# Perceiver block on one core: attention blocks of four heads by one key tile, first loads by quarters, split second biases

## The chip, the cores and the metric

One core of one Trainium2 chip. The metric is the device time of one launch in microseconds (us), as the median of several runs; the kernel before takes 550.61 us.

## The reference, cut to what matters

```python
# x: (2, 128, 512), ctx: (2, 2048, 512); D = 512, 16 heads of 32
x = x + cross_attention(layernorm(x), ctx, mask)   # softmax(q k^T + mask) v, then @ wo.T + bo
x = x + causal_self_attention(layernorm(x))        # softmax(q k^T * scale) v, then @ Wo.T + bo
xt = layernorm(x).reshape(256, 512)
scores = softmax(xt @ gate_w.T)                    # 8 experts, the two best keep their weight
combine = sum(one_hot(top_idx) * weights)
y = sum over e: combine[:, e] * ((silu(xt @ w1[e] + b1[e]) * (xt @ w3[e] + b3[e])) @ w2[e] + b2[e])
z = (silu(xt @ sw1 + sb1) * (xt @ sw3 + sb3)) @ sw2 + sb2
out = x + y + z
```

## The kernel before

The cross attention runs in four stages (two batches by two halves of the heads, eight heads each). A stage projects keys (K) and values (V) of 2048 context rows in eight chunks; each operand is split into a high and a low part, so that a product is three matmuls. It then makes the scores (S) of 16 units (8 heads by 2 halves of the keys), their maxima on DVE and their exponentials (E) on ACT, transposes the probabilities in 32 steps (A), copies each step out of PSUM on ACT or DVE, and multiplies by the values (O). A step is two heads by two key tiles, and the sums of even and odd key tiles land in different rows of the bank O; at the end of a stage they are scaled by the broadcast factors (rb, normalise), added, and folded together by a matmul with a constant. The causal self attention and nine experts (eight and the shared one) follow. Every engine follows the same list, `order(s)`, in program order, and waits on semaphores.

Of the kernel before, what the change touches and what calls it, by code (L numbers as in the profile page):

```python
# [31 lines left out]
P = 128  # L32
# [19 lines left out]
PAIRS = HS // 2  # L52
STAGE_STEPS = PAIRS * KT // 2
# [6 lines left out]
BSTEPS = 4  # L60
GSTEPS = PAIRS * BSTEPS
GROUPS = STAGE_STEPS // GSTEPS

SCORES_AT = {8: 9, 11: 10, 17: 12, 19: 13, 23: 15}
SCORES_BEHIND = {7: 11, 15: 14}
EXPS_AT = {5: (8,), 11: (9, 10), 13: (11,), 19: (12, 13), 21: (14,), 27: (15,)}
# [4 lines left out]
FACTORS_AT = {26: (0,), 27: (1, 2, 3), 28: (4, 5, 6, 7, 8)}  # L73
# [3 lines left out]
PTS = 2 * HPC  # L77
PB = 12
RUN = 8
KROWS = 3 * HD + 1  # L80
WARM = 11
# [4 lines left out]
GATE_STEPS = 3 + 6 * B  # L86
FC = 4


def perceiver_kernel(nc, x, ctxT, mask, xwT, xbias, awT, abias, rowbias, gateT,  # L90
# [8 lines left out]
    with ctx:  # L99
# [23 lines left out]
        fold = sb("fold", [P, 2, P])  # L123
# [19 lines left out]
        pt = sb("pt", [P, PB // BSTEPS, BSTEPS, BANK], F32, att)  # L143
# [7 lines left out]
        oraw = sb("oraw", [P, 2, PAIRS, T], F32, att)  # L151
# [6 lines left out]
        def pt_of(g):  # L158

            return pt[:, g % PB // BSTEPS, g % BSTEPS, :]  # L160

        fac_rep = prob[:, 0, 0:2 * UNITS * HD].rearrange("p (a i l d) -> p a i l d", a=PAIRS, i=2, l=2)

# [24 lines left out]
        b2s = sb("b2s", [NE, D], F32, late)  # L188
# [15 lines left out]
        combT = sb("combT", [NE, TOK], F32, late)  # L204
# [49 lines left out]

        s_mm, nmx_made, exp_done = sem("s_mm"), sem("nmx_made"), sem("exp_done")
# [4 lines left out]
        o_normed, o_summed, fold_made, fold_mm, a_done = (  # L260
            sem(n) for n in ("o_normed", "o_summed", "fold_made", "fold_mm", "a_done"))
# [13 lines left out]
            sem(n) for n in ("gate_mm", "gate_step", "gate_exp", "combT_mm", "combT_out", "b2_mm", "acc_step"))  # L275
        eraw_in = [sem(f"eraw_in_{n}") for n in ("w1", "w3", "w2")]
# [13 lines left out]
        def order(s):  # L290
            ends = [("rb", s), ("normalise", s), ("oproj", 0), ("fold", s)]

            if s == 0:

                out = [("K", 0), ("V", 0), ("x", 0), ("K", 1), ("q", 0), ("K", 2), ("q", 1), ("split_q", 0), ("split_q", 1),
                       ("V", 1), ("load_q", 0)]
# [4 lines left out]
            out += [("K", 3), ("V", 2), ("K", 4), ("V", 3), ("S", 0), ("E", 0), ("K", 5), ("S", 1), ("E", 1),  # L301
# [3 lines left out]
            for g in range(BSTEPS, STAGE_STEPS):  # L305
# [6 lines left out]
                if (g - BSTEPS) % RUN == RUN - 1:  # L312
                    for n in range(g - BSTEPS - RUN + 1, g - BSTEPS + 1):
                        out += [("O", n)]
                        out += [("S", SCORES_BEHIND[n])] if n in SCORES_BEHIND else []
            out += [("O", g) for g in range(STAGE_STEPS - RUN, STAGE_STEPS)]
# [14 lines left out]
        def block_of(g):  # L331
            block = g // BSTEPS
            return block % PAIRS, block // PAIRS, g % BSTEPS

# [4 lines left out]
        def opens_third(g):  # L339

            mine = BY_ACT if g in BY_ACT else BY_DVE
            return g == min(n for n in mine if n // BSTEPS == g // BSTEPS)
# [46 lines left out]

        def up_bank(f):  # L390

            return TP[:, f, :] if f < 3 else O[:, :]
# [5 lines left out]
        def _(sp):  # L398
            def first():
                sp.dma_start(mask_u, mask).then_inc(mask_in, 16)  # L400
                sp.dma_start(craw[:, 0], ctxT[0, 0]).then_inc(craw_in[0], 16)
# [27 lines left out]
            def stage(s):  # L429
# [5 lines left out]
                for what, n in order(s):  # L435
                    if what == "K" and n % 2:
                        stack_keys(s, n)
                        if s == 0 and n == 1:
                            store_queries()
# [18 lines left out]
            sp.dma_start(b2s[:, :], eb2).then_inc(ffn_small_in, 16)  # L458
# [10 lines left out]
            for b in range(B):  # L469
                sp.wait_ge(acc_step, B * NE + b + 1)  # L470
                sp.dma_start(out[b], x1[:, b, :]).then_inc(out_stored, 16)
            sp.wait_ge(out_stored, 16 * B)
# [3 lines left out]
        def _(pool):  # L476
# [22 lines left out]
            def mask_row():  # L499
                pool.wait_ge(mask_made, 1)  # L500
                nc.gpsimd.tensor_scalar(mask_nan[:, 0:1], mask_nan[:, 0:1], -3.0e38, 10.0, ALU.mult, ALU.mult).then_inc(mask_made, 1)
# [17 lines left out]
            def factors(s, n):  # L519
# [11 lines left out]
                elif n >= 5:  # L531
                    o, i = (n - 5) // 2, (n - 5) % 2
                    pool.wait_ge(fac_step, 5 * s + 5)
                    pool.wait_ge(t_mm, s * STAGE_STEPS + (PAIRS + 1) * BSTEPS)
                    nc.gpsimd.tensor_tensor(
                        fac_rep[:, 2 * o:2 * o + 2, i, :, :],
                        fac[:, o, i, :].rearrange("p (a l) -> p a l", l=2).unsqueeze(3).to_broadcast([P, 2, 2, 2 * HD]),
                        nmin[:, o, :].rearrange("p (a l) -> p a l", l=2).unsqueeze(3).to_broadcast([P, 2, 2, 2 * HD]),
                        ALU.mult).then_inc(fac_made, 1)
# [8 lines left out]
            def folding():  # L548
                nc.gpsimd.memset(fold[:, :, :], 0.0).then_inc(fold_made, 1)
                pool.wait_ge(fold_made, 1)  # L550
                pool.wait_ge(consts, 3)
                for q in range(HPC):
                    rows = slice(q * HD, (q + 1) * HD)
                    for n in range(2):
                        at = n * 2 * HD + q // 2 * HD
                        nc.gpsimd.tensor_copy(fold[rows, n, at:at + HD], ident[rows, rows]).then_inc(fold_made, 1)
                pool.wait_ge(fold_made, 1 + 2 * HPC)

            constants()
            folding()  # L560
# [6 lines left out]
            pool.wait_ge(v_mm, STAGES * NCH)  # L567
            nc.gpsimd.memset(causal[:, :], 0.0).then_inc(consts, 1)
# [8 lines left out]
            for n in range(B * HPC):  # L577
                pool.wait_ge(ss_rd, n + 1)
                nc.gpsimd.tensor_tensor(sc_s[:, n], sc_s[:, n], srd[:, n, :].unsqueeze(2).to_broadcast([P, IC, T]),
                                        ALU.mult).then_inc(ss_normed, 1)  # L580


        @block.tensor
        def _(pe):
# [72 lines left out]
            def project_v(s, c):  # L657
# [5 lines left out]
                if c == 1 and s > 0:  # L663
                    pe.wait_ge(o_out, s * GROUPS)
# [7 lines left out]
            def scores(s, u):  # L672
# [11 lines left out]
                if u == 1:  # L684
                    if s == 0:
                        pe.wait_ge(q_made, 2)
                    else:
                        pe.wait_ge(a_done, OC * s)
# [12 lines left out]
            def fold_outputs(s):  # L701
                pe.wait_ge(fold_made, 1 + 2 * HPC)
                pe.wait_ge(o_summed, s + 1)
                for n in range(2):
                    mm = nc.tensor.matmul(S[:, 2, 0:OC * T].rearrange("p (o t) -> p o t", o=OC), fold[:, n, :],
                                          oraw[:, 0, :, :].rearrange("p (o n) t -> p n o t", n=2)[:, n],
                                          start=(n == 0), stop=(n == 1))
                mm.then_inc(fold_mm, 1)

            def transposes(s, g):  # L710
                p, half, j = block_of(g)
                if j == 0:
                    pe.wait_ge(exp_done, UNITS * s + HS * half + 2 * p + 2)
                if g >= TB:
                    wait_pt(pe, s, g - TB)
                elif g < 2:
                    pe.wait_ge(k_out, s * NCH + NCH - 1 + g)
                else:
                    pe.wait_ge(v_out, (s + 1) * NCH - 1)
                for k in range(2):  # L720
                    for hl in range(2):
                        keys = slice((2 * j + k) * P, (2 * j + k + 1) * P)
                        mm = nc.tensor.transpose(TP[:, g % TB, (2 * k + hl) * P:(2 * k + hl + 1) * P],  # L723
                                                 home(2 * p + hl)[:, keys], ident[:, :])
                mm.then_inc(t_mm, 1)

            def times_v(s, g):
                p, half, j = block_of(g)
# [3 lines left out]
                elif g % GSTEPS == 0:  # L732
                    pe.wait_ge(o_out, s * GROUPS + g // GSTEPS)
                for k in range(2):
                    kt = half * KT // 2 + 2 * j + k
                    for hl in range(2):
                        rows, at = slice((2 * hl + k) * HD, (2 * hl + k + 1) * HD), (2 * k + hl) * P
                        mm = nc.tensor.matmul(O[rows, p * T:(p + 1) * T], v[:, kt, 2 * p + hl, :], pt_of(g)[:, at:at + P],  # L738
                                              start=(j == 0), stop=(j == BSTEPS - 1))
                mm.then_inc(pv_mm, 1)  # L740

            def broadcast_factors(s):
                pe.wait_ge(fac_made, 4 * (s + 1))
                for p in range(PAIRS):
                    for i in range(2):
                        mm = nc.tensor.transpose(S[:, i, p * T:(p + 1) * T],
                                                 fac_rep[:, p, i, :, :].rearrange("p l d -> p (l d)"), ident[:, :])
                mm.then_inc(rb_mm, 1)

            def stage(s):  # L750
                for what, n in order(s):
# [12 lines left out]
                    elif what == "fold":  # L764
# [819 lines left out]
```

## Time and profile before

| what | us |
|---|---|
| median of 3 runs (lowest, highest) | 550.61 (550.54, 551.63) |
| the profiled execution's own time | 551.54 |
| its span in the trace | 549.7 |
| PE busy in the span | 536.1 (98%) |
| DVE busy | 349.4 (64%) |
| ACT busy | 270.0 (49%) |
| POOL busy | 86.4 (16%) |

The mean granted TensorE clock was 0.997 of full speed. The chain of work that ended last is 82% PE, 7% DVE, 4% DMA and 3% ACT. A time of one instruction is from its start to its end; matmuls are pipelined, so a run of them takes less than the sum.

### The profile page before, as it was taken

What the parts mean: (1) busy time and instruction counts of PE and PEld (TensorE: products, weight loads), DVE (VectorE), ACT (ScalarE), POOL (GpSimd) and SP (SyncE); (2) the same over time, 40 slices, a digit from 0 to 9 for tenths busy, and PEclk for the clock granted to TensorE, in tenths of its full rate; (3) what the DMA queues carried; (4) which work ended last, traced back from release to release, by engine and by line L of the source; (5) the groups of instructions that cost most, each with busy time, mean ns of one, the idle gap of its engine ahead of it and who ended that gap; (6) DMA issues with size and microseconds to landing.
All of it is one profiled execution on the core that took longest, in us unless ns stands there. A gap on an engine that the chain in (4) does not pass through costs nothing.

```text
span 549.7 us, 11726 instructions
## 1 busy us (share of the span) xinstructions
PE 536.1 (98%) x4790; PEld 489.1 (89%) x4790; DVE 349.4 (64%) x517; ACT 270.0 (49%) x475; POOL 86.4 (16%) x91
## 2 busy tenths in 40 slices
PE   7999899999999999999999999999999999999997
PEld 6999888999989999989999885885989999999996
DVE  7645767456774557673667676567758667666643
ACT  3215578123686124693135783663653654545521
POOL 4400561000742001822000002132000000000000
PEclk8999999999999999999999999999999999999999
DMA  8689933297922497721577893120434654655201
GB/s 307 185 252 238 223 96 107 79 231 190 230 80 74 129 251 185 178 87 47 130 183 149 227 410 155 46 109 1 163 145 153 221 170 152 224 173 209 76 1 38
DMA packets 34633, 86.64 MB, mean 158 GB/s; under 512 B 5373, under 2 KB 12541, under 8 KB 30344
## 3 DMA queue, kind: packets, MB, share of 16 engines
q1 hardware_dynamic: 25322, 66.18, 40.7%
q10 hardware_dynamic: 9264, 19.79, 11.8%
q8 instruction: 34, 0.56, 0.4%
q14 instruction: 13, 0.11, 0.1%
HBM read 59.20 MB, written 1.59 MB: 111 GB/s over the span
## 4 chain that ended last, share of the span: by engine, by line
PE 82%; DVE 7%; DMA 4%; ACT 3%; issue 2%; SPq 1%; ACTq 1%; DVEq 0%
PE TP L591 29%; PE O L591 11%; PE TP L723 10%; PE S L591 9%; PE O L738 5%; PE S L697 4%; PE TP L597 3%; PE S L597 3%; DVE nmx L1274 2%; ACT c_hi L1026 1%; PE S L874 1%; PE O L597 1%; SPq L421 1%; DMA craw<-ctxT 1%; DMA wraw<-xwT 1%
## 5 line engine op out<-in xcount | busy, mean ns | idle before, releaser
L1072 ACT ACTIVATE prob<-S,nmx 128x1024 f32<-128x1024 f32 x64 | 71.8, 1122 | 41.1 <-DVE nmx L1274 41.1
L1274 DVE TENSOR_REDUCE nmx<-S 128x1 f32<-128x1024 f32 x64 | 78.0, 1219 | 19.7 <-PE S L697 19.1
L591 PE MATMUL TP<-c_hi,w_hi 128*128 128x256 f32 x256 | 75.2, 294 | 4.8 <-DVE c_lo L1229 2.5
L591 PE MATMUL TP<-c_lo,w_hi 128*128 128x256 f32 x256 | 73.0, 285 | 0.0
L591 PE MATMUL TP<-c_hi,w_lo 128*128 128x256 f32 x256 | 72.9, 285 | 0.0
L723 PE MATMUL TP<-ident,prob 128*128 128x128 f32 x512 | 63.6, 274 | 0.7 <-ACT pt L1058 0.7
L723 PEld LDWEIGHTS TP<-ident,prob 128*128 128x128 f32 x512 | 57.1, 140 | 7.5 <-ACT pt L1058 0.9
L1386 DVE TENSOR_TENSOR e_lo<-eraw,e_hi 128x2048 fp32r<-128x2048 f32 x27 | 61.7, 2284 | 3.3 <-ACT e_hi L1124 3.2
L591 PE MATMUL TP<-x_hi,e_hi 128*128 128x256 f32 x208 | 58.7, 282 | 0.0
L591 PE MATMUL TP<-x_lo,e_hi 128*128 128x256 f32 x208 | 58.6, 282 | 0.0
L591 PE MATMUL TP<-x_hi,e_lo 128*128 128x256 f32 x208 | 58.5, 281 | 0.0
L591 PEld LDWEIGHTS TP<-c_hi,w_hi 128*128 128x128 f32 x256 | 49.4, 193 | 8.5 <-DVE c_lo L1235 4.0
L1235 DVE TENSOR_TENSOR c_lo<-craw,c_hi 128x1024 fp32r<-128x1024 f32 x19 | 23.3, 1225 | 50.9 <-ACT c_hi L1026 50.9
L1124 ACT CAST e_hi<-eraw 128x2048 fp32r<-128x2048 f32 x27 | 51.3, 1907 | 5.3 <-PE S L591 5.2
L1058 ACT COPY pt<-TP 128x512 f32<-128x512 f32 x76 | 41.9, 590 | 16.7 <-PE TP L723 15.7
L591 PEld LDWEIGHTS TP<-c_lo,w_hi 128*128 128x128 f32 x256 | 49.6, 194 | 0.5
L591 PEld LDWEIGHTS TP<-c_hi,w_lo 128*128 128x128 f32 x256 | 49.6, 194 | 0.0
L697 PE MATMUL S<-kst,qst 97*128 97x512 f32 x128 | 43.5, 421 | 0.0
L1320 DVE COPY pt<-TP 128x512 f32<-128x512 f32 x52 | 34.1, 685 | 13.8 <-PE TP L723 12.7
L1301 DVE TENSOR_SCALAR pt<-TP,bias_x 128x256 fp32r<-128x256 f32 x64 | 27.9, 477 | 19.0 <-PE TP L591 18.9
L591 PEld LDWEIGHTS TP<-x_lo,e_hi 128*128 128x128 f32 x208 | 39.5, 190 | 0.4
L591 PEld LDWEIGHTS TP<-x_hi,e_hi 128*128 128x128 f32 x208 | 39.4, 190 | 0.3
(191 smaller groups left out, 1212.1 us busy)
## 6 DMA issues: line engine op xcount, KB each, us to landing
eraw<-w SPq DMA_DIRECT2D x27, 1024.0 KB, 4.8
kst<-pt SPq DMA_DIRECT2D x192, 128.0 KB, 3.8
craw<-ctxT ACTq DMA_DIRECT2D x29, 512.0 KB, 4.0
wraw<-xwT ACTq DMA_DIRECT2D x8, 512.0 KB, 5.5
craw<-ctxT SPq DMA_DIRECT2D x3, 512.0 KB, 8.4
qst<-q_parts SPq DMA_DIRECT2D x18, 64.0 KB, 2.4
prob<-xwT SPq DMA_DIRECT2D x1, 1024.0 KB, 9.2
q_parts<-prob SPq DMA_DIRECT2D x2, 512.0 KB, 3.5
```

The costliest lines, as they stand in the source:

```text
L591: mm = nc.tensor.matmul(out_ap, l, r, start=(ic == 0 and n == 0), stop=(ic == IC - 1 and n == 2))
L597: mm = nc.tensor.matmul(out_ap, a(ic), b(ic), start=(ic == 0), stop=(ic == IC - 1))
L697: mm = nc.tensor.matmul(S[:, 2 * (u % 2) + n, :], qst[0:KROWS, h // HPC, h % HPC, :], kst[0:KROWS, h // HPC, h % HPC, keys], start=True, s ...
L723: mm = nc.tensor.transpose(TP[:, g % TB, (2 * k + hl) * P:(2 * k + hl + 1) * P], home(2 * p + hl)[:, keys], ident[:, :])
L738: mm = nc.tensor.matmul(O[rows, p * T:(p + 1) * T], v[:, kt, 2 * p + hl, :], pt_of(g)[:, at:at + P], start=(j == 0), stop=(j == BSTEPS - 1))
L1058: nc.scalar.copy(pt_of(g), TP[:, g % TB, :]).then_inc(pt_out[0], 1)
L1072: nc.scalar.activation(home(h), S[:, 2 * (u % 2):2 * (u % 2) + 2, :].rearrange("p n k -> p (n k)"), ACT.Exp, bias=nmx[one], accum_out=den[ ...
L1124: nc.scalar.copy(e_hi(slot)[:, k], eraw[:, k]).then_inc(e_hi_made, 1)
L1274: nc.vector.tensor_reduce(nmx[:, h // HPC, half, h % HPC:h % HPC + 1], S[:, 2 * (u % 2):2 * (u % 2) + 2, :].rearrange("p n k -> p (n k)"), ...
L1301: i = nc.vector.tensor_scalar(part[0][:, o].bitcast(F32R), TP[:, n % 2, o * CK:(o + 1) * CK], bias_x[:, 1, oc:oc + 1], None, ALU.add)
L1320: nc.vector.tensor_copy(pt_of(g), TP[:, g % TB, :]).then_inc(pt_out[1], 1)
L1386: nc.vector.tensor_tensor(e_lo(slot)[:, k], eraw[:, k], f32(e_hi(slot)[:, k]), ALU.subtract).then_inc(e_made, 1)
```

## The change

A step of the attention becomes four heads by one key tile. The four heads of a step fill the four groups of rows of O, and the two halves of the keys lie beside each other in its columns, with one copy out of O for each stage. The normalisation scales 512 columns, adds the halves and the bias in one operation, and the fold with its constant goes. Eight steps A, before four, now stand ahead of the score unit 8 and among the V projections; the thirds of `pt` are used in the order 0, 2, 1. The first context chunk is loaded in four pieces and the first key weights in two; ACT instead of DVE makes the high part of these weights, and the value weights move to the SP queue. The second biases are split into three groups of rows, so that their matmul is one in fp32r; the rows are prepared on POOL. The last half of the last expert's output is made, added and stored in two pieces.

```diff
-BSTEPS = 4
-GSTEPS = PAIRS * BSTEPS
+BSTEPS = KT // 2
-BY_ACT = (0, 2, 4, 5, 9, 10, 11, 12, 13, 17, 18, 19, 20, 21, 24, 25, 27, 28, 30)
+BY_ACT = (0, 1, 4, 6, 10, 11, 13, 14, 18, 19, 20, 23, 25, 27, 28, 30)
-RUN = 8
+THIRD = 4
-WARM = 11
+WARM = 8
...
-            return pt[:, g % PB // BSTEPS, g % BSTEPS, :]
+            return pt[:, (0, 2, 1)[g % PB // THIRD], g % THIRD, :]
...
# order(s), the stages after the first
-                       ("V", 1), ("fold", s - 1)]
...
-                    ("V", 5), ("C", 0), ("S", 5), ("E", 5), ("V", 6), ("C", 1), ("A", 0), ("A", 1), ("S", 6),
-                    ("A", 2), ("A", 3), ("E", 6), ("S", 7), ("E", 7), ("V", 7), ("W", 1), ("C", 2), ("S", 8)]
+                        ("V", 5), ("C", 0), ("S", 5), ("A", 0), ("A", 1), ("A", 2), ("A", 3), ("E", 5), ("S", 6), ("V", 6), ("C", 1),
+                        ("E", 6), ("A", 4), ("A", 5), ("A", 6), ("A", 7), ("S", 7), ("S", 8), ("E", 7), ("V", 7), ("W", 1), ("C", 2),
+                        ("E", 8)]
...
# order(0)
+                        ("K", 6), ("S", 2), ("E", 2), ("K", 7), ("S", 3), ("E", 3), ("W", 0), ("V", 5), ("C", 0), ("S", 4),
+                        ("A", 0), ("A", 1), ("A", 2), ("A", 3), ("E", 4), ("S", 5), ("V", 6), ("C", 1), ("E", 5),
+                        ("A", 4), ("A", 5), ("A", 6), ("A", 7), ("S", 6), ("S", 7), ("E", 6), ("V", 7), ("E", 7), ("W", 1), ("C", 2),
+                        ("S", 8), ("E", 8)]
...
# SP, first loads
-                sp.dma_start(craw[:, 0], ctxT[0, 0]).then_inc(craw_in[0], 16)
+                for ic in range(IC):
+                    sp.dma_start(craw[:, 0, ic], ctxT[0, 0][:, ic]).then_inc(first_craw_in[ic], 16)
+                sp.dma_start(wraw[:, 1], xwT[2][:, :, 0:HW]).then_inc(wraw_in[1], 16)
...
# ACT, first loads and splits
+            def load_first_keys():
+                for half in range(2):
+                    parts = slice(2 * half, 2 * half + 2)
+                    act.dma_start(wraw[:, 0, parts], xwT[1][:, parts, 0:HW]).then_inc(first_wraw_in[half], 16)
...
                 for ic in range(IC):
+                    act.wait_ge(first_craw_in[ic], 16)
                     nc.scalar.copy(c_hi[:, 0, ic], craw[:, 0, ic]).then_inc(first_c, 1)
+                    if ic % 2 == 0:
+                        act.wait_ge(first_wraw_in[ic // 2], 16)
+                    nc.scalar.copy(w_hi[:, 0, ic], wraw[:, 0, ic]).then_inc(first_w, 1)
...
# POOL, second biases
+            pool.wait_ge(gate_step, GATE_STEPS)
+            for part in (0, 2):
+                nc.gpsimd.tensor_copy(combp[:, :, part * HD:part * HD + NE], comb[:, :, :]).then_inc(comb_split, 1)
+            pool.wait_ge(comb_split, 2)
+            nc.gpsimd.tensor_tensor(combp[:, :, HD:HD + NE], comb[:, :, :], f32(combp[:, :, 0:NE]), ALU.subtract).then_inc(comb_split, 1)
...
# PE
             def project_v(s, c):
...
+                if c == NCH - 2:
+                    wait_pt(pe, s, 2)
...
-            def fold_outputs(s):
-                pe.wait_ge(fold_made, 1 + 2 * HPC)
-                pe.wait_ge(o_summed, s + 1)
...
             def transposes(s, g):
...
+                elif g in (2, 5):
+
+                    pe.wait_ge(v_out, s * NCH + (5 if g == 2 else 7))
+                for hl in range(HPC):
+                    mm = nc.tensor.transpose(TP[:, g % TB, hl * P:(hl + 1) * P], home(HPC * o + hl)[:, j * P:(j + 1) * P], ident[:, :])
...
             def times_v(s, g):
...
+                for hl in range(HPC):
+                    mm = nc.tensor.matmul(O[hl * HD:(hl + 1) * HD, (half * OC + o) * T:(half * OC + o + 1) * T],
+                                          v[:, half * BSTEPS + j, HPC * o + hl, :], pt_of(g)[:, hl * P:(hl + 1) * P],
+                                          start=(j == 0), stop=(j == BSTEPS - 1))
...
             def broadcast_factors(s):
-                for p in range(PAIRS):
-                    for i in range(2):
-                        mm = nc.tensor.transpose(S[:, i, p * T:(p + 1) * T],
-                                                 fac_rep[:, p, i, :, :].rearrange("p l d -> p (l d)"), ident[:, :])
+                for i in range(2):
+                    for o in range(OC):
+                        mm = nc.tensor.transpose(S[:, 0, (i * OC + o) * T:(i * OC + o + 1) * T],
+                                                 fac_rep[:, i, o, :, :].rearrange("p l d -> p (l d)"), ident[:, :])
...
-                    mm = nc.tensor.matmul(S[:, B + b, :], combT[:, b * T:(b + 1) * T], b2s[:, :], start=True, stop=True)
+                    mm = nc.tensor.matmul(S[:, B + b, :], combT[:, b * T:(b + 1) * T], b2p[:, :], start=True, stop=True)
...
# the last expert, second batch: two halves of 256 columns
+                    for bank, cols in down_parts(e, slot, b):
...
# DVE, normalise
-                nc.vector.tensor_tensor(oraw[:, 0, :, :], oraw[:, 0, :, :], oraw[:, 1, :, :], ALU.add).then_inc(o_summed, 1)
...
+                    nc.vector.scalar_tensor_tensor(aT[:, oc, b * T:(b + 1) * T], oraw[:, 0, o, :], bias_x[:, 2, oc:oc + 1],
+                                                   oraw[:, 1, o, :], ALU.add, ALU.add).then_inc(a_done, 1)
```

## Rows read from the trace of the kernel before

**Rows 1.** The chain that ended last, 0 to 24 us: start us, us, what.

```profile
0.75 5.45 DMA wraw<-xwT
...
11.28 6.00 PE TP L591 x39
...
21.03 3.02 PE S L597 x14
```

**Rows 2.** Instructions by shape, PE: busy us, mean ns, then idle time before.

```profile
L746 PE MATMUL S<-ident,prob 128*128 128x128 f32 x32 | 4.2, 274 | 0.0
L705 PE MATMUL S<-oraw,fold 128*128 128x256 f32 x16 | 4.1, 379 | 0.0
...
L926 PE MATMUL S<-b2s,combT 9*128 9x512 f32 x4 | 2.0, 613 | 0.0
```

**Rows 3.** The same view, ACT, exponentials and copies of probabilities.

```profile
L1072 ACT ACTIVATE prob<-S,nmx 128x1024 f32<-128x1024 f32 x64 | 71.8, 1122 | 41.1 <-DVE nmx L1274 41.1
...
L1058 ACT COPY pt<-TP 128x512 f32<-128x512 f32 x76 | 41.9, 590 | 16.7 <-PE TP L723 15.7
```

More of the change, by code:

```diff
@@ L51 @@
 KT = S2 // P
-PAIRS = HS // 2
-STAGE_STEPS = PAIRS * KT // 2
+STAGE_STEPS = OC * KT
 UNITS = 2 * HS
-BSTEPS = 4
-GSTEPS = PAIRS * BSTEPS
[L62 to L68, printed above, removed]
-BY_ACT = (0, 2, 4, 5, 9, 10, 11, 12, 13, 17, 18, 19, 20, 21, 24, 25, 27, 28, 30)
+BSTEPS = KT // 2
+SCORES_AT = {9: 9, 11: 10, 12: 12, 17: 13, 19: 14}
+SCORES_BEHIND = {5: 11, 15: 15}
+EXPS_AT = {11: (9, 10), 12: (11,), 14: (12,), 19: (13, 14), 20: (15,)}
+BY_ACT = (0, 1, 4, 6, 10, 11, 13, 14, 18, 19, 20, 23, 25, 27, 28, 30)
 BY_DVE = tuple(g for g in range(STAGE_STEPS) if g not in BY_ACT)
-FACTORS_AT = {26: (0,), 27: (1, 2, 3), 28: (4, 5, 6, 7, 8)}
+FACTORS_AT = {21: (0,), 22: (1, 2, 3), 24: (4, 5, 6, 7, 8)}
 LOAD_C_AT = {8: 3, 14: 4, 20: 5}
@@ L86 @@
 GATE_STEPS = 3 + 6 * B
+KG = 3 * HD
 FC = 4
@@ L122, in perceiver_kernel @@
         spare = sb("spare", [P, 3])
-        fold = sb("fold", [P, 2, P])
         proj = ExitStack()
@@ L142, in perceiver_kernel @@
         v = sb("v", [P, KT, HS, HD], F32, att)
-        pt = sb("pt", [P, PB // BSTEPS, BSTEPS, BANK], F32, att)
+        pt = sb("pt", [P, PB // THIRD, THIRD, BANK], F32, att)
         nmx = sb("nmx", [P, OC, 2, HPC], F32, att)
@@ L149, in perceiver_kernel @@
         dsum = sb("dsum", [P, OC, HPC], F32, att)
-        oraw = sb("oraw", [P, 2, PAIRS, T], F32, att)
+        oraw = sb("oraw", [P, 2, OC, T], F32, att)
         prob = sb("prob", [P, 4, S2], F32, att)
@@ L187, in perceiver_kernel @@
         ebs = sb("ebs", [P, 2, NE, FC], F32, late)
-        b2s = sb("b2s", [NE, D], F32, late)
+        b2s = sb("b2s", [KG, D], F32, late)
+        b2p = sb("b2p", [KG, D], F32R, late)
+        combp = sb("combp", [P, B, KG], F32R, late)
         causal = sb("causal", [P, T], F32, late)
@@ L203, in perceiver_kernel @@
         comb = sb("comb", [P, B, NE], F32, late)
-        combT = sb("combT", [NE, TOK], F32, late)
+        combT = sb("combT", [KG, TOK], F32R, late)
         self_ = ExitStack()
@@ L253, in perceiver_kernel @@
         first_c, first_w, first_rest = sem("first_c"), sem("first_w"), sem("first_rest")
+        first_craw_in = [sem(f"first_craw_in_{ic}") for ic in range(IC - 1)] + [craw_in[0]]
+        first_wraw_in = [sem("first_wraw_in"), wraw_in[0]]
         s_mm, nmx_made, exp_done = sem("s_mm"), sem("nmx_made"), sem("exp_done")
@@ L259, in perceiver_kernel @@
         fac_step, fac_exp, fac_made, rb_mm = sem("fac_step"), sem("fac_exp"), sem("fac_made"), sem("rb_mm")
-        o_normed, o_summed, fold_made, fold_mm, a_done = (
-            sem(n) for n in ("o_normed", "o_summed", "fold_made", "fold_mm", "a_done"))
+        o_normed, a_done = sem("o_normed"), sem("a_done")
         late_w = [sem(f"late_w{i}") for i in range(5)]
@@ L275, in perceiver_kernel @@
             sem(n) for n in ("gate_mm", "gate_step", "gate_exp", "combT_mm", "combT_out", "b2_mm", "acc_step"))
+        b2_in, parts_zero, b2_split, comb_split = (sem(n) for n in ("b2_in", "parts_zero", "b2_split", "comb_split"))
         eraw_in = [sem(f"eraw_in_{n}") for n in ("w1", "w3", "w2")]
@@ L290, in order @@
         def order(s):
-            ends = [("rb", s), ("normalise", s), ("oproj", 0), ("fold", s)]
+            ends = [("rb", s), ("normalise", s), ("oproj", 0)]
             if s == 0:
-                out = [("K", 0), ("V", 0), ("x", 0), ("K", 1), ("q", 0), ("K", 2), ("q", 1), ("split_q", 0), ("split_q", 1),
+                out = [("K", 0), ("V", 0), ("x", 0), ("K", 1), ("q", 0), ("split_q", 0), ("q", 1), ("split_q", 1), ("K", 2),
                        ("V", 1), ("load_q", 0)]
@@ L299, in order @@
                 out = [("K", 0), ("V", 0), ("rb", s - 1), ("normalise", s - 1), ("K", 1), ("K", 2),
-                       ("V", 1), ("fold", s - 1)]
-            out += [("K", 3), ("V", 2), ("K", 4), ("V", 3), ("S", 0), ("E", 0), ("K", 5), ("S", 1), ("E", 1),
[3 rows of a table removed]
+                       ("V", 1)]
+            if s == 0:
+                out += [("K", 3), ("V", 2), ("K", 4), ("V", 3), ("K", 5), ("S", 0), ("E", 0), ("V", 4), ("S", 1), ("E", 1),
[4 rows of a table added]
+            else:
+                out += [("K", 3), ("V", 2), ("K", 4), ("V", 3), ("S", 0), ("E", 0), ("K", 5), ("S", 1), ("E", 1),
[4 rows of a table added]
             for g in range(BSTEPS, STAGE_STEPS):
@@ L311, in order @@
                     out += [("load", LOAD_C_AT[g])]
-                if (g - BSTEPS) % RUN == RUN - 1:
-                    for n in range(g - BSTEPS - RUN + 1, g - BSTEPS + 1):
+                if g % BSTEPS == THIRD - 1:
+                    for n in range(g - THIRD - BSTEPS + 1, g - THIRD + 1):
                         out += [("O", n)]
                         out += [("S", SCORES_BEHIND[n])] if n in SCORES_BEHIND else []
-            out += [("O", g) for g in range(STAGE_STEPS - RUN, STAGE_STEPS)]
+            out += [("O", g) for g in range(STAGE_STEPS - BSTEPS, STAGE_STEPS)]
             return out + (ends if s + 1 == STAGES else [])
@@ L332, in block_of @@
             block = g // BSTEPS
-            return block % PAIRS, block // PAIRS, g % BSTEPS
+            return block % OC, block // OC, g % BSTEPS
         def wait_pt(eng, s, g):
@@ L341, in opens_third @@
             mine = BY_ACT if g in BY_ACT else BY_DVE
-            return g == min(n for n in mine if n // BSTEPS == g // BSTEPS)
+            return g == min(n for n in mine if n // THIRD == g // THIRD)
         def home(h):
@@ L388, in self_bank, with down_parts @@
             return TP[:, bank, :] if bank < 3 else O[:, :]
+        def down_parts(e, slot, b):
+            if isinstance(e, int) and e == NE - 1 and b == B - 1:
+                return [(2 * slot + b + 2 * n, slice(n * D // 2, (n + 1) * D // 2)) for n in range(2)]
+            return [(2 * slot + b, slice(0, D))]
         def up_bank(f):
@@ L437, in stage @@
                         stack_keys(s, n)
-                        if s == 0 and n == 1:
-                            store_queries()
+                    elif what == "q" and n == 1:
+                        store_queries()
             first()
@@ L457, in _ @@
             sp.dma_start(ebs[:, :, :, :], eb).then_inc(ffn_small_in, 16)
-            sp.dma_start(b2s[:, :], eb2).then_inc(ffn_small_in, 16)
+            sp.wait_ge(parts_zero, 1)
+            for part in range(3):
+                sp.dma_start(b2s[part * HD:part * HD + NE, :], eb2).then_inc(b2_in, 16)
             sp.wait_ge(s_mm, STAGES * UNITS)
@@ L469, in _ @@
             for b in range(B):
-                sp.wait_ge(acc_step, B * NE + b + 1)
-                sp.dma_start(out[b], x1[:, b, :]).then_inc(out_stored, 16)
-            sp.wait_ge(out_stored, 16 * B)
+                for n, (_bank, cols) in enumerate(down_parts(NE - 1, 0, b)):
+                    sp.wait_ge(acc_step, B * NE + b + n + 1)
+                    sp.dma_start(out[b][:, cols], x1[:, b, cols]).then_inc(out_stored, 16)
+            sp.wait_ge(out_stored, 16 * (B + 1))
         @block.gpsimd
@@ L500, in mask_row @@
                 pool.wait_ge(mask_made, 1)
+                pool.wait_ge(w_made, 1)
                 nc.gpsimd.tensor_scalar(mask_nan[:, 0:1], mask_nan[:, 0:1], -3.0e38, 10.0, ALU.mult, ALU.mult).then_inc(mask_made, 1)
@@ L533, in factors @@
                     pool.wait_ge(fac_step, 5 * s + 5)
[L534 to L539, printed above, removed]
+                    pool.wait_ge(t_mm, s * STAGE_STEPS + (OC + 1) * BSTEPS)
+                    nc.gpsimd.tensor_tensor(fac_rep[:, i, o, :, :], fac[:, o, i, :].unsqueeze(2).to_broadcast([P, HPC, HD]),
+                                            nmin[:, o, :].unsqueeze(2).to_broadcast([P, HPC, HD]), ALU.mult).then_inc(fac_made, 1)
             def constants():
@@ L546, in constants @@
                                         base=0, pattern=[[-1, P]], channel_multiplier=1).then_inc(consts, 1)
[L548 to L557, printed above, removed]
             constants()
-            folding()
             mask_row()
@@ L567, in _ @@
             pool.wait_ge(v_mm, STAGES * NCH)
+            nc.gpsimd.memset(b2s[:, :], 0.0).then_inc(parts_zero, 1)
             nc.gpsimd.memset(causal[:, :], 0.0).then_inc(consts, 1)
@@ L580, in _ @@
                                         ALU.mult).then_inc(ss_normed, 1)
+            pool.wait_ge(b2_in, 48)
+            nc.gpsimd.tensor_copy(b2p[:, :], b2s[:, :]).then_inc(b2_split, 1)
+            pool.wait_ge(b2_split, 1)
+            third = slice(2 * HD, KG)
+            nc.gpsimd.tensor_tensor(b2p[third, :], b2s[third, :], f32(b2p[third, :]), ALU.subtract).then_inc(b2_split, 1)
+            pool.wait_ge(b2_split, 2)
+            nc.gpsimd.memset(f32(combp[:, :, :]), 0.0).then_inc(parts_zero, 1)
+            pool.wait_ge(parts_zero, 2)
+            pool.wait_ge(gate_step, GATE_STEPS)
[3 more added lines that the diff above has]
+            nc.gpsimd.tensor_tensor(combp[:, :, HD:HD + NE], comb[:, :, :], f32(combp[:, :, 0:NE]), ALU.subtract).then_inc(comb_split, 1)
         @block.tensor
@@ L699, in scores @@
                 mm.then_inc(s_mm, 1)
-            def fold_outputs(s):
-                pe.wait_ge(fold_made, 1 + 2 * HPC)
-                pe.wait_ge(o_summed, s + 1)
[L704 to L708, printed above, removed]
             def transposes(s, g):
-                p, half, j = block_of(g)
+                o, half, j = block_of(g)
                 if j == 0:
-                    pe.wait_ge(exp_done, UNITS * s + HS * half + 2 * p + 2)
+                    pe.wait_ge(exp_done, UNITS * s + HS * half + (o + 1) * HPC)
                 if g >= TB:
                     wait_pt(pe, s, g - TB)
-                elif g < 2:
+                if g < 2:
                     pe.wait_ge(k_out, s * NCH + NCH - 1 + g)
[L718 to L724, printed above, removed]
+                elif g in (2, 5):
+                    pe.wait_ge(v_out, s * NCH + (5 if g == 2 else 7))
+                for hl in range(HPC):
+                    mm = nc.tensor.transpose(TP[:, g % TB, hl * P:(hl + 1) * P], home(HPC * o + hl)[:, j * P:(j + 1) * P], ident[:, :])
                 mm.then_inc(t_mm, 1)
             def times_v(s, g):
-                p, half, j = block_of(g)
+                o, half, j = block_of(g)
                 wait_pt(pe, s, g)
@@ L731, in times_v @@
                     pe.wait_ge(v_out, (s + 1) * NCH)
[L732 to L739, printed above, removed]
+                for hl in range(HPC):
+                    mm = nc.tensor.matmul(O[hl * HD:(hl + 1) * HD, (half * OC + o) * T:(half * OC + o + 1) * T],
+                                          v[:, half * BSTEPS + j, HPC * o + hl, :], pt_of(g)[:, hl * P:(hl + 1) * P],
+                                          start=(j == 0), stop=(j == BSTEPS - 1))
                 mm.then_inc(pv_mm, 1)
@@ L763, in stage @@
                         broadcast_factors(n)
-                    elif what == "fold":
-                        fold_outputs(n)
                     elif what == "oproj":
@@ L909, in gate @@
             def gate():
-                pe.wait_ge(ffn_small_in, 48)
+                pe.wait_ge(ffn_small_in, 32)
                 pe.wait_ge(xT_out, 3 * B)
@@ L916, in weights_transposed @@
             def weights_transposed():
-                pe.wait_ge(gate_step, GATE_STEPS)
+                pe.wait_ge(comb_split, 3)
                 for b in range(B):
-                    mm = nc.tensor.transpose(S[0:NE, 0, b * T:(b + 1) * T], comb[:, b, :], ident[:, :])
+                    mm = nc.tensor.transpose(S[0:KG, 0, b * T:(b + 1) * T], f32(combp[:, b, :]), ident[:, :])
                 mm.then_inc(combT_mm, 1)
@@ L975, in down @@
                 for b in range(B):
-                    mm = products(S[:, 2 * slot + b, :],
-                                  lambda ic: (g_hi[:, slot, ic, b * T:(b + 1) * T], g_lo[:, slot, ic, b * T:(b + 1) * T]),
-                                  lambda ic: (e_hi(slot)[:, 2, ic, :], e_lo(slot)[:, 2, ic, :]),
-                                  *([inner_ready] if b == 0 else []))
-                    mm.then_inc(y_mm, 1)
+                    for bank, cols in down_parts(e, slot, b):
+                        mm = products(S[:, bank, cols],
+                                      lambda ic: (g_hi[:, slot, ic, b * T:(b + 1) * T], g_lo[:, slot, ic, b * T:(b + 1) * T]),
+                                      lambda ic: (e_hi(slot)[:, 2, ic, cols], e_lo(slot)[:, 2, ic, cols]),
+                                      *([inner_ready] if b == 0 else []))
+                        mm.then_inc(y_mm, 1)
             def expert(e, slot, first_one, last_one):
@@ L990, in expert @@
                         gate()
-                    if f == 2 and first_one:
+                    if f == 3 and first_one:
                         weights_transposed()
@@ L1028, in first, with outputs_out @@
             def first():
-                load_w(0)
+                load_first_keys()
                 act.wait_ge(consts, 2)
                 nc.scalar.activation(std[:, 0:1], epsc[:, 0:1], ACT.Sqrt)
-                act.wait_ge(craw_in[0], 16)
                 for ic in range(IC):
+                    act.wait_ge(first_craw_in[ic], 16)
                     nc.scalar.copy(c_hi[:, 0, ic], craw[:, 0, ic]).then_inc(first_c, 1)
+                    if ic % 2 == 0:
+                        act.wait_ge(first_wraw_in[ic // 2], 16)
+                    nc.scalar.copy(w_hi[:, 0, ic], wraw[:, 0, ic]).then_inc(first_w, 1)
                 split_w()
+                ln_sqrt(0, 0)
                 split_c(0, 1)
-                for b in range(B):
-                    ln_sqrt(0, b)
+                ln_sqrt(0, 1)
                 split_c(0, 2)
-            def outputs_out(s, n):
-                act.wait_ge(pv_mm, s * STAGE_STEPS + (n + 1) * GSTEPS)
-                if n == 0 and s > 0:
-                    act.wait_ge(fold_mm, s)
-                nc.scalar.copy(oraw[:, n, :, :].rearrange("p a t -> p (a t)"), O[:, :]).then_inc(o_out, 1)
+            def outputs_out(s):
+                act.wait_ge(pv_mm, (s + 1) * STAGE_STEPS)
+                if s > 0:
+                    act.wait_ge(a_done, OC * s)
+                nc.scalar.copy(oraw[:, :, :, :].rearrange("p i o t -> p (i o t)"), O[:, :]).then_inc(o_out, 1)
             def probabilities_out(s, g):
                 act.wait_ge(t_mm, s * STAGE_STEPS + g + 1)
-                if g < 2 * BSTEPS and opens_third(g):
+                if g < PB and (0, 2, 1)[g // THIRD] < 2 and opens_third(g):
                     for k in range(HPC):
-                        act.wait_ge(k_stacked[k][g // BSTEPS], KST * 2 * (s + 1))
-                if 2 * BSTEPS <= g < PB and s > 0:
+                        act.wait_ge(k_stacked[k][(0, 2, 1)[g // THIRD]], KST * 2 * (s + 1))
+                if THIRD <= g < 2 * THIRD and s > 0:
                     act.wait_ge(pv_mm, s * STAGE_STEPS)
@@ L1068, in exps @@
                         act.wait_ge(rb_mm, s)
-                if half == 1 and h % 2 == 0:
-                    act.wait_ge(t_mm, s * STAGE_STEPS + (h // 2 + 1) * BSTEPS)
+                if half == 1 and h % HPC == 0:
+                    act.wait_ge(t_mm, s * STAGE_STEPS + (h // HPC + 1) * BSTEPS)
                 one = (slice(None), h // HPC, half, slice(h % HPC, h % HPC + 1))
@@ L1083, in stage @@
                             load_c(s + 1, n + CS - NCH)
-                        if n == 1 and not last:
+                        if n == (5 if s == 0 else 1) and not last:
                             load_w(s + 1)
@@ L1096, in stage @@
                         probabilities_out(s, n)
-                    elif what == "O" and n % GSTEPS == GSTEPS - 1:
-                        outputs_out(s, n // GSTEPS)
+                    elif what == "O" and n == STAGE_STEPS - 1:
+                        outputs_out(s)
                     elif what == "F" and n == 1:
@@ L1223, in first_quarter @@
             def first_quarter(ic):
-                nc.vector.tensor_copy(w_hi[:, 0, ic], wraw[:, 0, ic]).then_inc(first_w, 1)
+                dve.wait_ge(first_c, ic + 1)
+                nc.vector.tensor_tensor(c_lo[:, 0, ic], craw[:, 0, ic], f32(c_hi[:, 0, ic]), ALU.subtract).then_inc(
+                    first_rest if ic < IC - 1 else c_made[0], 1)
                 dve.wait_ge(first_w, ic + 1)
@@ L1312, in probabilities_out @@
                 dve.wait_ge(t_mm, s * STAGE_STEPS + g + 1)
-                if g < 2 * BSTEPS and opens_third(g):
+                if g < PB and (0, 2, 1)[g // THIRD] < 2 and opens_third(g):
                     for k in range(HPC):
-                        dve.wait_ge(k_stacked[k][g // BSTEPS], KST * 2 * (s + 1))
-                if 2 * BSTEPS <= g < PB and s > 0:
+                        dve.wait_ge(k_stacked[k][(0, 2, 1)[g // THIRD]], KST * 2 * (s + 1))
+                if THIRD <= g < 2 * THIRD and s > 0:
                     dve.wait_ge(pv_mm, s * STAGE_STEPS)
@@ L1324, in normalise @@
                 dve.wait_ge(rb_mm, s + 1)
-                dve.wait_ge(o_out, (s + 1) * GROUPS)
-                nc.vector.tensor_tensor(oraw[:, :, :, :].rearrange("p i a t -> p (i a t)"),
-                                        S[:, 0:2, :].rearrange("p n k -> p (n k)"),
-                                        oraw[:, :, :, :].rearrange("p i a t -> p (i a t)"), ALU.mult).then_inc(o_normed, 1)
+                dve.wait_ge(o_out, s + 1)
+                nc.vector.tensor_tensor(oraw[:, :, :, :].rearrange("p i o t -> p (i o t)"), S[:, 0, :],
+                                        oraw[:, :, :, :].rearrange("p i o t -> p (i o t)"), ALU.mult).then_inc(o_normed, 1)
                 dve.wait_ge(o_normed, s + 1)
-                if s > 0:
-                    dve.wait_ge(fold_mm, s)
-                nc.vector.tensor_tensor(oraw[:, 0, :, :], oraw[:, 0, :, :], oraw[:, 1, :, :], ALU.add).then_inc(o_summed, 1)
-            def folded_out(s):
                 half, b = s % 2, s // 2
-                dve.wait_ge(fold_mm, s + 1)
                 for o in range(OC):
                     oc = half * OC + o
-                    nc.vector.tensor_scalar(aT[:, oc, b * T:(b + 1) * T], S[:, 2, o * T:(o + 1) * T],
-                                            bias_x[:, 2, oc:oc + 1], None, ALU.add).then_inc(a_done, 1)
+                    nc.vector.scalar_tensor_tensor(aT[:, oc, b * T:(b + 1) * T], oraw[:, 0, o, :], bias_x[:, 2, oc:oc + 1],
+                                                   oraw[:, 1, o, :], ALU.add, ALU.add).then_inc(a_done, 1)
             def stage(s):
@@ L1362, in stage @@
                         normalise(n)
-                    elif what == "fold":
-                        folded_out(n)
                     elif what == "x":
@@ L1507, in add_expert @@
                 for b in range(B):
-                    dve.wait_ge(y_mm, B * e + b + 1)
                     dve.wait_ge(acc_step, B * (e + 1))
-                    nc.vector.scalar_tensor_tensor(x1[:, b, :], S[:, 2 * slot + b, :], comb[:, b, bass.ds(e, 1)],
-                                                   x1[:, b, :], ALU.mult, ALU.add).then_inc(acc_step, 1)
+                    for n, (bank, cols) in enumerate(down_parts(e, slot, b)):
+                        dve.wait_ge(y_mm, B * e + b + n + 1)
+                        nc.vector.scalar_tensor_tensor(x1[:, b, cols], S[:, bank, cols], comb[:, b, bass.ds(e, 1)],
+                                                       x1[:, b, cols], ALU.mult, ALU.add).then_inc(acc_step, 1)
             def expert(e, slot, first_one, last_one):
```

16 lines of the change are left out of this document (5 added, 11 removed), and 2 rows, old and new, of the table out.

## The prediction

> PE bounds the kernel: it is busy for 98% of the span and almost never waits after the start, so a matmul taken away shortens the run, and a wait that the new order brings lengthens it.
>
> Taken away on PE: sixteen fold instructions of 256 fp32 columns. Fourteen such instructions in a row took 3.02 us, 0.216 us each [rows 1], so 3.4 us. Half of the 32 broadcast transposes go, 4.2 us for all [rows 2], so about 2 us. The second biases' four fp32 instructions of 512 columns (about twice 0.216 us each) become two in fp32r: about 1.2 us. Transposes of probabilities and products with the values keep number and shape. Sum 6.6 us.
>
> At the start the key weights land at 6.20 us, and DVE needs until 11.28 us for the four quarters [rows 1]. With the high part on ACT, about a fifth of that time goes (1 us), and pieces that land earlier should give 1.5 us more: 2.5 us. The last add and store of half the columns give about 0.5 us, and the shorter end of the last stage 0.5 us. Together 10.1 us.
>
> New waits: after V6, ACT copies the values (0.6 us), then makes an exponential (1.12 us), and only then copies A4 (0.59 us) [rows 3]. PE meanwhile has A4, A5 and A6, about 0.5 us each; A5 wants the values out, A7 wants A4 out. I estimate 0.7 to 1 us of waiting in each of four stages, 3 us in all, with a little more where ACT is dense later. Net about 7 us.
>
> The strongest way to slower: the denser chains of copies, maxima and exponentials make PE wait over 2.5 us more in each stage, which takes back all of it, at about 552 us.
>
> I predict 543.5 us, 539.5 to 548 us; faster by over 0.2% 0.93, within 0.2% 0.03, slower by over 0.2% 0.04.

## The result and the profile after

The changed kernel takes 559.04 us (median of 4 runs, 558.02 to 561.64) against 550.88 us before: a ratio of 1.0156, with a 95% interval of 1.0124 to 1.0188. It is slower by 8.2 us. The profiled execution took 558.99 us, with a span of 557.2 us at a granted clock of 0.997, as before.

The page of the changed kernel, busy times: PE lost 2.9 us of busy time, and the span grew by 7.5 us.

```profile
span 557.2 us, 11635 instructions
## 1 busy us (share of the span) xinstructions
PE 533.2 (96%) x4762; PEld 483.3 (87%) x4762; DVE 350.5 (63%) x522; ACT 263.3 (47%) x463; POOL 84.8 (15%) x89
```

What PE waited for before (line waited for: us in all, times, longest):

```profile
PE TP L591 <- DVE c_lo L1229: 2.5, 4, 1.6
PE TP L591 <- DVE c_lo L1235: 2.3, 4, 1.4
PE S L776 <- POOL ident L545: 1.6, 1, 1.6
...
PE TP L723 <- ACT pt L1058: 0.7, 1, 0.7
```

The same view of the changed kernel:

```profile
PE TP L742 <- ACT pt L1080: 5.6, 12, 0.9
PE TP L742 <- DVE pt L1340: 3.1, 4, 0.8
PE TP L742 <- ACT prob L1094: 2.4, 2, 1.3
PE TP L620 <- DVE w_lo L1251: 2.0, 2, 1.7
PE S L788 <- POOL ident L569: 1.6, 1, 1.6
PE TP L620 <- DVE c_lo L1257: 1.4, 2, 1.1
PE TP L742 <- ACT v L1112: 1.3, 4, 0.3
PE S L726 <- DMA kst<-pt: 1.1, 2, 0.8
```

L742 is the transposes of the probabilities. They waited 0.7 us in the whole kernel before, and wait 12.4 us now (5.6 + 3.1 + 2.4 + 1.3); the counts of 4 say once in each stage. The Trainium skill, "Trainium Kernel Development and Optimization", section "Performance Expectations", says that matmul busy time is a poor gauge since matmuls are pipelined, and that LDWEIGHTS busy time is better. Here both shares fell by 2 points (PE from 98 to 96%, PEld from 89 to 87%), so neither tells where the time went; the waits do.

The rows that answer to [rows 2], with the work that PE was rid of (the fold's row is gone):

```profile
L760 PE MATMUL S<-ident,prob 128*128 128x128 f32 x16 | 2.5, 276 | 0.0
...
L939 PE MATMUL S<-b2p,combT 96*128 96x512 f32 x2 | 0.7, 428 | 0.0
```

The start, the chain of the changed kernel, beside [rows 1]: what lands at 8.90 us are the value weights, now on the SP queue behind the context pieces. The key projection does not wait for them: it begins at 5.64 us, against 8.20 us before, and then waits 1.7 us for the low part of its second quarter (the row of `w_lo` L1251 above).

```profile
3.00 5.90 DMA wraw<-xwT
8.92 1.05 ACT w_hi L1038
```

Where the time went, from the starts of the first matmuls in the two timelines (V5 is the sixth V projection of the first stage; a stage ends where the next begins its K projection, the last one where its output projection begins):

| stretch | before us | after us | difference |
|---|---|---|---|
| start to V5 of the first stage | 60.54 | 58.44 | -2.10 |
| V5 to the end of the first stage | 37.15 | 43.44 | +6.29 |
| second stage | 78.38 | 81.39 | +3.01 |
| third stage | 78.38 | 80.81 | +2.43 |
| fourth stage | 79.31 | 81.32 | +2.01 |
| the rest, to the end of the span | 215.94 | 211.80 | -4.14 |

The third stage, PE's timeline of the changed kernel (start us, us, then idle time in brackets). The steps are A0 to A2, A3, (V6), A4, A5 and A6, A7; a step of four transposes takes about 0.45 us (24 of them took 2.68 us before, from start to the next unit).

```profile
227.42 1.47 PE L742 MATMUL TP<-ident,prob 128*128 128x128 f32 x12
229.62 0.66 PE L742 MATMUL TP<-ident,prob 128*128 128x128 f32 x4 [0.73 <-ACT pt L1080]
230.04 0.70 PE L726 MATMUL S<-kst,qst 97*128 97x512 f32 x2
233.46 0.60 PE L742 MATMUL TP<-ident,prob 128*128 128x128 f32 x4
234.38 1.06 PE L742 MATMUL TP<-ident,prob 128*128 128x128 f32 x8 [0.33 <-ACT v L1112]
235.88 0.65 PE L742 MATMUL TP<-ident,prob 128*128 128x128 f32 x4 [0.43 <-ACT pt L1080]
...
253.65 1.93 PE L742 MATMUL TP<-ident,prob 128*128 128x128 f32 x16
256.37 2.10 PE L742 MATMUL TP<-ident,prob 128*128 128x128 f32 x16 [0.79 <-DVE pt L1340]
```

ACT's timeline of the same stage shows why (the last line is DVE's, the maximum for E6):

```profile
227.40 1.11 ACT L1094 ACTIVATE prob<-S,nmx 128x1024 f32<-128x1024 f32 x1 [1.62 <-DVE nmx L1294]
...
228.51 0.57 ACT L1112 COPY v<-O 128x512 f32<-128x512 f32 x1
228.97 1.09 ACT L1080 COPY pt<-TP 128x512 f32<-128x512 f32 x2
...
233.65 0.59 ACT L1112 COPY v<-TP 128x512 f32<-128x512 f32 x1 [2.49 <-PE TP L620]
234.14 1.12 ACT L1094 ACTIVATE prob<-S,nmx 128x1024 f32<-128x1024 f32 x1
235.15 0.20 ACT L1094 ACTIVATION_READ_ACCUMULATOR prob<-S,nmx 128x1 f32 x1
235.24 1.07 ACT L1080 COPY pt<-TP 128x512 f32<-128x512 f32 x2
...
255.11 1.11 ACT L1094 ACTIVATE prob<-S,nmx 128x1024 f32<-128x1024 f32 x1 [0.23 <-DVE nmx L1294]
...
256.12 0.19 ACT L1094 ACTIVATION_READ_ACCUMULATOR prob<-S,nmx 128x1 f32 x1
...
230.93 1.22 DVE L1294 TENSOR_REDUCE nmx<-S 128x1 f32<-128x1024 f32 x1
```

A0 is ready near 227.9 us, but its copy starts at 228.97, behind the exponential E4 and a copy of values; so A3, which needs A0's bank, starts about 0.9 us late. A5 waits for V6's copy (0.5 us late), A7 for A4's copy, which stands behind E6 (0.6 us). ACT had stood idle for 2.49 us before V6's copy, and for the last 1.5 us of them E6's maximum was made (at 232.15 us): E6 came later in the list. The last wait is the block's: A24 opens a block of four heads and needs E12 to E15. The profile names a DVE copy, which ended at 256.34; but A24 reuses the bank of A21, whose copy ended at 255.67, while E15 ended at 256.31, just ahead of A24 at 256.37 (0.9 us late). With A16 (0.3 us) that is 3.2 us in the stage. The second stage grew by 0.6 us more than the third: there PE also waits 0.8 us for stacked keys (the row of `kst<-pt`).

### The profile page after: what moved, and what is told of

Read it like the earlier page. It is cut to its first block, busy times and chain, and to the rows that moved or that the text cites. A ratio compares the mean times of both kernels' runs of the same rounds, so it can differ in the third digit from the quotient of the medians.

```text
span 557.2 us, 11635 instructions
## 1 busy us (share of the span) xinstructions
PE 533.2 (96%) x4762; PEld 483.3 (87%) x4762; DVE 350.5 (63%) x522; ACT 263.3 (47%) x463; POOL 84.8 (15%) x89
## 4 chain that ended last, share of the span: by engine, by line
PE 67%; DVE 10%; DMA 7%; SPq 5%; ACT 5%; issue 4%; ACTq 1%; DVEq 0%
PE TP L620 26%; PE S L620 9%; PE O L620 8%; PE TP L742 6%; SPq L443 5%; PE O L751 4%; DMA kst<-pt 4%; DVE nmx L1294 4%; PE S L726 3%; PE TP L626 3%; PE S L626 2%; ACT prob L1094 2%; DVE pt L1340 1%; DVE pt L1321 1%; PE S L886 1%
## 5 line engine op out<-in xcount | busy, mean ns | idle before, releaser
L742 PE MATMUL TP<-ident,prob 128*128 128x128 f32 x512 | 67.2, 276 | 12.4 <-ACT pt L1080 5.6
L742 PEld LDWEIGHTS TP<-ident,prob 128*128 128x128 f32 x512 | 56.5, 140 | 23.0 <-ACT prob L1094 7.4
L1340 DVE COPY pt<-TP 128x512 f32<-128x512 f32 x64 | 43.4, 689 | 39.8 <-PE TP L742 37.1
L1080 ACT COPY pt<-TP 128x512 f32<-128x512 f32 x64 | 35.5, 590 | 19.2 <-PE TP L742 17.6
L620 PEld LDWEIGHTS TP<-x_hi,e_lo 128*128 128x128 f32 x208 | 39.7, 191 | 0.0
```

The source lines that it names most:

```text
L620: mm = nc.tensor.matmul(out_ap, l, r, start=(ic == 0 and n == 0), stop=(ic == IC - 1 and n == 2))
L742: mm = nc.tensor.transpose(TP[:, g % TB, hl * P:(hl + 1) * P], home(HPC * o + hl)[:, j * P:(j + 1) * P], ident[:, :])
L1080: nc.scalar.copy(pt_of(g), TP[:, g % TB, :]).then_inc(pt_out[0], 1)
L1340: nc.vector.tensor_copy(pt_of(g), TP[:, g % TB, :]).then_inc(pt_out[1], 1)
```

## The experiments

### The outer parts alone

```diff
# the kernel before, with: the first loads and their splits, the split second biases,
# the last output in halves; attention blocks, fold and order as before
```

> The kernel before with only the outer parts of the change: the first loads by quarters, the split second biases and the last output in halves; the attention stages keep their blocks of two heads by two key tiles, the fold and the old order. Theory W (the loss lies in new waits of PE inside the four attention stages): the outer parts keep their gain, about 2.1 us at the start, 1.3 us at the biases, 0.5 us at the end, so 546.5 to 547.5 us. Rival L (the moved loads and the extra POOL work cost the time): 553 us or more.

Measured: 552.19 us (10 runs, 547.9 to 555.44) beside 551.34 before; ratio 1.0012, interval 0.9988 to 1.0037. So the attention stages carry the loss (559.04 against 552.19), but the outer parts do not give the 4 us that was expected; the time is nearer to the rival's 553 us. The profiled execution was one of the shorter, 548.88 us. In its trace the third stage takes 78.37 us, as before, but a copy by ACT waits 1.8 us for stacked keys in the first stage, and PE waits 1.2 us for them in the second. The kernel before has neither wait.

### The early steps A back in their old places

```diff
-("V", 5), ("C", 0), ("S", 5), ("A", 0), ("A", 1), ("A", 2), ("A", 3), ("E", 5), ("S", 6), ("V", 6), ("C", 1),
-("E", 6), ("A", 4), ("A", 5), ("A", 6), ("A", 7), ("S", 7), ("S", 8), ("E", 7), ("V", 7), ("W", 1), ("C", 2), ("E", 8)
+("V", 5), ("C", 0), ("S", 5), ("E", 5), ("V", 6), ("C", 1), ("A", 0), ("A", 1), ("S", 6),
+("A", 2), ("A", 3), ("E", 6), ("S", 7), ("E", 7), ("V", 7), ("W", 1), ("C", 2), ("S", 8),
+("A", 4), ("A", 5), ("A", 6), ("A", 7), ("E", 8)
# the same list in all stages; A2 waits for V6's values, V6 no longer for A2
```

In the first stage this list also makes the scores one place earlier among the projections, as in the kernel before.

> The changed kernel with one thing undone: the eight early steps A stand where the kernel before had its early ones (A0 to A3 after the projection V6, A4 to A7 after V7 and the score unit 8), each exponential ahead of them in the list; the waits between A2, V6 and A5 follow. Theory W: the waits of 0.9, 0.5 and 0.6 us per stage go, and about 5 us in the first stage, so about 548 us (545 to 551). Rival T (blocks of four heads load ACT and DVE too much, and the waits only move): 556 to 560 us.

Measured: 551.32 us (10 runs, 548.77 to 556.45), ratio 1.0003 to the kernel before, interval 0.9973 to 1.0032. That takes back 7.7 of the 8.2 us. PE's waits in its third stage (79.15 us long) lack the copies ahead of A3, A5 and A7; what is left is A24's wait and two small ones:

```profile
PE TP L731 <- DVE pt L1329: 1.0, 2, 0.8
PE TP L612 <- DVE c_lo L1246: 0.3, 1, 0.3
PE TP L731 <- ACT pt L1069: 0.2, 1, 0.2
```

The median is above the 548 us expected; the range given, to 551 us, is just missed. It is not the 556 us or more of the rival.

### Work in front of A24

```diff
             for g in range(BSTEPS, STAGE_STEPS):
+                if g == BSTEPS * 3:
+                    out += [("O", n) for n in range(2 * BSTEPS, 2 * BSTEPS + THIRD)]
                 out += [("A", g)]
# and the group of products behind A27 begins with step 20
```

> The changed kernel with the products with the values of steps 16 to 19 moved ahead of the step A24, whose first transpose waits for the exponential of the score unit 15. Theory W: PE has 1 us of work where it waited about 0.95 us, in each of four stages: about 555.2 us. Rival T: the wait moves to a later step, 558.5 to 559.5 us.

Measured: 554.64 us (4 runs, 553.25 to 555.71), ratio 1.0061, interval 1.0038 to 1.0084; expected 555.2 us. The third stage falls from 80.81 to 80.10 us, and the row of waits on the DVE copies (3.1 us, four times) is gone from its trace. In that stage the wait did not move. Four times 0.7 us is 2.8 of the 4.4 us gained (an estimate, the four stages taken as alike). In its trace PE was also 2.3 us earlier at the first stage's sixth V projection than in the trace of the changed kernel, and waited 0.7 us less for stacked keys, neither of which the edit touches; so it is partly luck that the time came so near to the expected one.

### Both edits of the order

> Both edits of the order together: the early steps A later, and the products of steps 16 to 19 ahead of A24. Theory W: the gains add, about 544 us (541 to 547), faster than the kernel before. Rival T: 555 us or more.

Measured: 549.11 us (10 runs, 546.55 to 552.79), ratio 0.996, interval 0.9933 to 0.9987: faster than the kernel before by 0.4%. The gain is smaller than expected (544 us), and no larger than that of the late parts alone, below (548.85 us). The third stage takes 78.43 us, no less than before, and PE's waits in it are

```profile
PE TP L614 <- DVE c_lo L1248: 0.3, 1, 0.3
PE TP L733 <- DVE pt L1331: 0.2, 1, 0.2
PE TP L733 <- ACT pt L1071: 0.2, 1, 0.2
```

### The start alone, and the late parts alone

Together these are the outer parts of the first experiment.

> The kernel before with only the start of the change: first context chunk in four loads, first key weights in two and their high part on ACT, value weights on the SP queue, the next stage's weights loaded later in the first stage. The trace of the outer parts together showed a lead of 2.4 us at the first V projection shrink to 1.2 us by the end of the first stage, and their other executions took up to 7 us longer than that one. Theory S (the loads of the first stage vary and keep what the early start gives): 550.5 to 554 us, with a spread of 4 us or more between executions where the kernel before has 2.6 us. Rival B (the biases and the last halves make the spread and take the gain back): 548 to 549.5 us, with a spread like before.

Measured: 551.02 us (10 runs, 550.12 to 554.08), ratio 0.9998, interval 0.9981 to 1.0015: no gain, a spread of 4.0 us against 2.5 us before. The profile fell on the longest run (554.08 us). In it PE reaches V5 1.44 us earlier than before (59.10 against 60.54), and loses more than that at one copy of probabilities, which waits for stacked keys. Its waits, PE's and ACT's, and the chain's piece:

```profile
PE TP L729 <- ACT pt L1072: 3.2, 1, 3.2
```

```profile
ACT pt L1072 <- DMA kst<-pt: 3.7, 1, 3.7
```

```profile
57.50 12.22 DMA kst<-pt
```

Soon after this wait the granted clock fell to 0.53 (the number before the DMA share), near the lower of its two levels, 1.2 GHz. The V projection there took 4.37 us from start to start, where the same one took 2.88 us before:

```profile
71.40:73.00 1.60, 1.60 (x9) 1.57 (x8) 1.60 (x3) 1.21 (x2) 0.00 (x0) 0.53 0.96 219
```

> The kernel before with only the late parts of the outer change: the second biases split into three groups of rows with one fp32r matmul, and the last output in halves. Theory S: the gain of the trace behind the attention stages stays, about 2.3 us of the 2.7 us that the span of the outer parts was shorter: 549 us, spread like the kernel before. Rival B: no gain, 551 us or more.

Measured: 548.85 us (5 runs, 547.86 to 549.9), ratio 0.9953, interval 0.9935 to 0.997: the expected 2.3 us or a little more.

## Why the prediction was wrong

The prediction was 543.5 us, 7 us faster, from about 10 us of removed time less 3 us of new waits; the kernel takes 559.0 us against 550.9.

(A0 to A31 are the 32 transposing steps of a stage, E0 to E15 its exponentials, V0 to V7 its projections of values.)

**The main cause.** The new order of the attention stages makes PE, the bottleneck, wait in every stage for ACT. Eight transposing steps now stand early, among exponentials and copies of values that ACT handles strictly in list order, and a block of four heads cannot open before four exponentials are made. In the third stage the starts of five steps slip by 0.9, 0.5, 0.6, 0.3 and 0.9 us, 3.2 us together; in the kernel before none slips there. Putting the eight steps back in the old places alone brought 559.0 to 551.3 us; giving PE the products of four steps (1.1 us) as work in front of the last block alone brought it to 554.6 us; both together to 549.1 us, 0.4% faster than before. The first of these edits also made the first stage's scores one place earlier again; in its trace the other three stages, where that does not enter, are 4.3 us shorter together. With the old attention blocks and all other parts of the change the kernel took 552.2 us. So the order around the blocks of four heads made the kernel slower. The blocks did not make it faster either: with both edits it took 549.1 us, and the second biases and the last output in halves alone, with the old attention, gave 548.9 us. The Trainium skill, "PSUM — Partial Sum Buffer", section "Engine vs sequencer instructions", calls ScalarE's queue strictly first in, first out; the trace agrees: ACT stood idle for 2.49 us before V6's copy, while a later exponential, whose maximum was made 1.5 us before that copy began, had to stay behind it.

**The step that failed: the size of the new waits**, put at 0.7 to 1 us in each stage, 3 us in all. The starts slip by 3.2 us in each of the last three stages and by 6.1 us in the first: 15.7 us in all, against about 0.85 us before. The two waits that it was worked out from were right: the step that wants V6's values and the one that wants A4's copy came 0.5 and 0.6 us late. But the reckoning stopped at that place. It missed the copy of A0 behind another exponential (0.9 us), and the opening of the last block (0.9 us), and took the first stage as one like the others. There seven steps slip (1.25 us before A0 and 1.5 us before A8, each for an exponential, and 1.1 us before A3, for a copy that itself waited for stacked keys), against one before, and the stretch from the sixth V projection grew by 6.3 us. The prediction's strongest way to slower, over 2.5 us more of waiting in each stage, is what happened; it had a chance of 0.04.

**PE bounds the kernel; what is removed counts.** Only partly borne out. In place, the fold took 0.68 us of PE per stage, and four transposes fewer save 0.43 us: 1.1 us per stage against 1.35 us as forecast. But with both edits of the order the third stage took 78.43 us against 78.38 us before: up to the sixth V projection it is 1.3 us shorter (40.81 against 42.10 us), behind it 1.3 us longer (37.62 against 36.28 us), and PE's waits there account for about 0.6 us of that. The second biases went from four instructions of 613 ns to two of 428 ns. With the biases and the last halves alone the kernel took 548.85 us, 2.5 us less than before (forecast 1.7 us for the two). Behind the last stage the stretch of the output projection fell from 8.70 to 6.86 us, without the fold and without a wait of 0.7 us for DVE.

**The start, forecast at 2.5 us: this step failed too.** PE did begin early (5.64 against 8.20 us) and was 2.1 us ahead at the sixth V projection. It did not shorten the run: the start alone gave 551.0 us against 551.4. Transfers fill that stretch: their share is 0.94 from 40 to 72 us before and 1.01 after, and the next stage's weights, loaded later by this change, now land in that stretch. The key projection leaves its pieces in the buffer `pt`, from which transfers stack them (`kst<-pt`), and the copies of A0 and its neighbours may not overwrite them before that; in the profile of the start alone the stacking took 12.22 us and the copy waited 3.7 us for it, and at the granted clock of 0.53 that followed the next V projection took 1.5 us longer. In all six kernels with this start a copy by ACT waits for stacked keys in the first stage, by 1.3 to 3.7 us; in the kernel before and with the second biases and the last halves alone none does. In the changed kernel:

```profile
ACT pt L1080 <- DMA kst<-pt: 1.4, 1, 1.4
```

Here is the stretch in both kernels (us, busy times by engine, granted clock, DMA share, GB/s), before and then after:

```profile
40.00:72.00 32.00, 30.57 (x242) 29.46 (x241) 20.75 (x29) 16.94 (x26) 10.20 (x6) 1.00 0.94 230
```

```profile
40.00:72.00 32.00, 28.12 (x220) 26.22 (x219) 19.28 (x28) 15.88 (x25) 9.13 (x6) 1.00 1.01 253
```

**What stays open.** The start alone, and the second biases and last halves alone, together should give about 548.5 us, but both in one kernel gave a median of 552.2 us, with single executions from 547.9 to 555.4 us. The long executions of that kernel were not profiled, so it is not shown that longer waits for stacked keys lengthen them. The later time of the weight load was not tried apart from the rest of the start, so which part of the start brings those waits is open. With both edits of the order the kernel took 549.1 us against an expected 544. In its trace the first three stages kept nothing of the work removed, and PE waited 2.0 us for stacked keys in the second; what else lengthens the stages behind the sixth V projection was not found.

## What to carry to other kernels

When a step is made of more inputs (four heads instead of two), list for each step what must be made before it and what stands ahead of that in its engine's queue, for every stage and to the end of it; one place worked out is not the sum. Work removed from the bottleneck engine is worth its time in place only if the rest of the order stays as tight, and every slip of a start counts against it: here 3.2 us of slips stood against 1.1 us of removed work in a stage. Where a stretch is full of transfers, an earlier start of compute may only wait later: 2.1 us of lead gave nothing here.

## What the runs showed of the hardware

The profile's name for a releaser can be a bystander that ended last: the copy named for the last block's step ended 0.03 us after the exponential that the step waits for. By the program the step does not wait for the copy that was named, only for an earlier one, which ended 0.7 us before it started. A wait can also cost PE more than its idle time: PE was idle for 0.73 us before the step A3 of the third stage, which started 0.86 us late, since a run of transposes begins one each 0.11 us while a single one lasts 0.27 us.

After an idle stretch of 3.23 us PE ran on at the full clock of 2.4 GHz for about 1 us (granted clock 1.00 from 70.0 to 71.4 us, with the start alone), and then at a granted clock of 0.53 from 71.4 to 73.0 us; matmuls of 256 columns, which began one each 0.12 us before, then began one each 0.21 us.
